# Attention with 32-row and 32-column products, a maximum by query and exponentials by key, on one core of Trainium2

### What is the reference?

```python
def _feature_map(x, fm_w, fm_b):
    z = jnp.einsum('nshd,ed->nshe', x, fm_w) + fm_b
    return jnp.concatenate([jnp.exp(z), jnp.exp(-z)], axis=-1)
...
v, k, q = (_feature_map(x, fm_w, fm_b) for x in (v, k, q))
scores = jnp.einsum('nqhd,nkhd->nhqk', q, k) / jnp.sqrt(jnp.float32(EMBED))
attn = jax.nn.softmax(scores, axis=-1)
out = jnp.einsum('nhql,nlhd->nqhd', attn, v)
out = out.reshape(N, S, HEADS * EXP_DIM)
return out @ fc_w.T + fc_b
...
x = x + jnp.tanh(g_xattn[0]) * _L0_xattn_ref(ctx_1024, ctx_1024, _layernorm(x, axis=-1), ...)
x = x + jnp.tanh(g_ffn[0]) * _L0_ffn_ref(_layernorm(x, axis=-1), ...)
```

### Which lines change?

All of the attention stage is rewritten.

- Scores are computed twice. By query (128 queries on partitions, 120 keys as columns, four groups at a time) only for the maximum, which VectorE takes with a minus sign; and by key (120 keys on partitions, 256 queries as columns) for the exponentials. Both use the unsplit float32 features of one head, 32 rows of the array for each product. The maximum is split in two by GpSimd, turned, and added to the scores by key with a further product of 32 rows.
- The exponentials come out with keys on partitions, so they aren't turned or copied. The value product uses the 32 features of a head as the array's columns, and four heads fill the 128 partitions of the result. A second product of 32 columns gathers the sums of all heads in one bank.
- VectorE inverts the sums at once for a batch; eight transfers for a batch write them to DRAM and read them back spread over the partitions; GpSimd multiplies by them.
- The output is by feature already, so it isn't turned, and the projection is in plain float32, 8 products for a batch where 24 of split parts were.
- The loop is written out: 22 iterations of four quarters, in which features of batch i+2, the maximum of batch i+1, the scores and values of batch i, and later steps of batches i-1 to i-3 are side by side. Products made before the first batch (the warm-up) go.

```diff
-            def scores(s, b, p):
-                u, g, t = UNITS * b + s, s % G, s // G
-                if not (isinstance(b, int) and u < 2):
-                    pe.wait_ge(shifted, u - 1)
...
-                for n, (q, k) in enumerate(((f_hi, k_hi), (f_hi, k_lo), (f_lo, k_hi))):
-                    ins = pe.matmul(score_ps[s % 2][:, 0:HG * KC], q[p][:, g, t * P:t * P + P], k[p][:, g, :],
-                                    start=(n == 0), stop=(n == 2))
...
-                for h in range(HG):
-                    ins = pe.transpose(probT_ps[s % 2][0:KC, h * P:h * P + P],
-                                       prob[s % 4][:, h * KC:h * KC + KC], ident[:, :])
...
-                    ins = pe.matmul(value_ps[s % 2][:, h * (EXP + 1):(h + 1) * (EXP + 1)],
-                                    probT[s % 2][:, h * P:h * P + P], v_one[p][:, HG * g + h, :],
+            def key_max(b, c, g):
+                t, f = c // 2, feat[b % NF]
+                for i, j in enumerate(PAIRS[c % 2]):
+                    rows = slice(EXP * j, EXP * j + EXP)
+                    ins = pe.matmul(max_ps[i][:, g * KC:g * KC + KC], f[rows, g, t * P:t * P + P], f[rows, g, N:],
                                     start=True, stop=True)
...
+            def score(b, q, half):
+                g, f = 2 * (q // 2) + half, feat[b % NF]
+                for i, j in enumerate(PAIRS[q % 2]):
+                    rows = slice(EXP * j, EXP * j + EXP)
+                    pe.matmul(score_ps[i][0:KC, half * N:half * N + N], f[rows, g, N:], f[rows, g, 0:N],
+                              start=True, stop=False)
+
+            def less_max(b, q, half):
+                g = 2 * (q // 2) + half
+                for i, j in enumerate(PAIRS[q % 2]):
+                    rows = slice(EXP * j, EXP * j + EXP)
+                    ins = pe.matmul(score_ps[i][0:KC, half * N:half * N + N], add_max[rows, g, :],
+                                    max_rows[b % 2][rows, :], start=False, stop=True)
...
+            def scores(i, c):
+                bm, bs, q = i + 1, (i if c > 0 else i - 1), (c - 1) % 4
...
+                    pe.wait_ge(max_taken, 2 * (4 * bm + c))
...
+                    pe.wait_ge(exp_done, 2 * (4 * bs + q))
+                for g in range(G):
+                    if there(bm):
+                        key_max(bm, c, g)
+                    if there(bs):
+                        if g % 2 == 0:
+                            score(bs, q, g // 2)
+                        else:
+                            less_max(bs, q, g // 2)
...
+            def values(b, h, half):
...
+                for j in range(HG):
+                    rows = slice(EXP * j, EXP * j + EXP)
+                    ins = pe.matmul(value_ps[rows, half * N:half * N + N], v[b % 2][:, g * P + EXP * j:g * P + EXP * j + EXP],
+                                    probT[h][:, j, half * N:half * N + N], start=True, stop=True)
...
+                for t in range(T):
+                    for j in range(HG):
+                        rows = slice(EXP * j, EXP * j + EXP)
+                        ins = pe.matmul(sum_ps[rows, 0:P], sum_into[:, T * g + t, :],
+                                        probT[h][:, j, half * N + t * P:half * N + t * P + P],
+                                        start=(g == 0 and t == 0), stop=(g == G - 1 and t == T - 1))
...
+            def project(b, t):
...
+                for g in range(G):
+                    ins = pe.matmul(bank_b[:, 0:D], attnT[b % 2][:, g, t * P:t * P + P], fc_w[:, g, :],
+                                    start=(g == 0), stop=(g == G - 1))
...
+            def take_max(b, c):
+                t = c // 2
+                dve.wait_ge(max_filled, 4 * b + c + 1)
...
+                for i, j in enumerate(PAIRS[c % 2]):
+                    dve.tensor_reduce(neg_max[t][:, j, :], max_ps[i][:, 0:G * KC].rearrange("p (g k) -> p g k", k=KC),
+                                      AX, ALU.max, negate=True).then_inc(max_taken, 1)
...
+            def exponents(b, q):
...
+                    act.activation(probT[h][:, j, :], score_ps[i][0:KC, :], ACT.Exp, scale=SCALE).then_inc(exp_done, 1)
...
+            def spread_recip(b):
+                sp.wait_ge(recip_done, b + 1)
...
+                for j in range(HG):
+                    sp.dma_start(recip_at[b % 4, j, :, :], recip[b % 2][EXP * j:EXP * j + T * G, :]
+                                 ).then_inc(recip_out, 16)
...
+                for j in range(HG):
+                    sp.dma_start(recip_rows[b % 2][EXP * j:EXP * j + EXP, :, :].rearrange("p g n -> p (g n)"),
+                                 recip_from[b % 4, j, :].partition_broadcast(EXP)).then_inc(recip_in[b % 2], 16)
```

More of the change, by code:

```diff
@@ L48, in take, with uses, there @@
         return tensor
[L64 to L113, removed]
+QUARTERS = range(4)
+ITERATIONS = range(-3, B + 3)
+A_ORDER = [("maxT", 1, 0, 0), ("cT", 0, 2, 0), ("z", 0, 2, 1), ("maxT", 0, 1, 2), ("z", 1, 2, 2), ("z", 2, 2, 2),
+           ("z", 3, 2, 3)]
+B_ORDER = [("v", 0, 0, 0), ("fc", 1, -3, 0), ("logits", 0, -3, 1), ("fc", 0, -2, 2), ("logits", 1, -3, 3)]
+V_ORDER = [("xnT", 0, 2, 0), ("x2T", 0, -3, 0), ("values", 1, -1, 1), ("x2T", 1, -3, 2), ("values", 0, 0, 3)]
+def uses(order):
+    table = {}
+    for i in ITERATIONS:
+        for step, part, offset, _ in order:
+            if 0 <= i + offset < B:
+                table[step, part, i + offset] = len(table)
+    return table
+A_USE, B_USE, V_USE = uses(A_ORDER), uses(B_ORDER), uses(V_ORDER)
+def there(b):
+    return 0 <= b < B
 def attention(nc, dram, keep, arena):
@@ L126, in attention @@
         ident, logits = keep["ident"], keep["logits"]
+        NX, NB, NF = 3, 6, 3
+        PAIRS = ((0, 1), (2, 3))
         block_w = sb("block_w", [P, 2, P])
@@ L231, in _ @@
         def _(sp):
[L232 to L240, removed]
@@ L303, in inv_std2, with add_bias @@
                 pool.tensor_tensor(rstd2[t][:, :], var_eps2[:, :], neg_half[:, 0:1], ALU.pow).then_inc(rstd2_done, 1)
[L305 to L308, removed]
+            def add_bias(b):
+                pool.wait_ge(x_loaded[b % NX], 32 * (b // NX + 1))
+                pool.wait_ge(dve_const, 3)
+                if b >= NB:
+                    pool.wait_ge(x1_done, T * (b - NB) + T)
@@ L309, in add_bias @@
                 for t in range(T):
-                    ins = pool.tensor_tensor(x_bias[p][:, t, :], x_in[p][:, t, :], fc_bias[:, :], ALU.add)
+                    ins = pool.tensor_tensor(x_bias[b % NB][:, t, :], x_in[b % NX][:, t, :], fc_bias[:, :], ALU.add)
                 ins.then_inc(x_bias_done, 1)
[L313 to L327, removed]
-            for i in range(2):
-                pool.tensor_tensor(fc_lo[:, 2 * i:2 * i + 2, :], fc_w[i][:, :, :],
-                                   fc_hi[:, 2 * i:2 * i + 2, :].bitcast(F32), ALU.subtract).then_inc(fc_lo_done, 1)
-            pool.wait_ge(dve_const, 3)
-            add_bias(0, 0)
-            def batch(b, p):
-                first, last = isinstance(b, int) and b == 0, isinstance(b, int) and b == B - 1
-                if not last:
-                    inv_std1(b + 1)
-                if not first:
-                    inv_std2(b - 1, 0)
-                    inv_std2(b - 1, 1)
-                if not last:
-                    for g in range(G):
-                        block_keys(b + 1, 1 - p, g)
-                    add_bias(b + 1, 1 - p)
@@ L346, in _, with split_max @@
-            over_batches(pool, batch)
-            for t in range(T):
-                inv_std2(B - 1, t)
+            def split_max(b, t):
+                n = T * b + t + 1
+                pool.wait_ge(max_taken, 8 * b + 4 * t + 4)
+                if b >= 1:
+                    pool.wait_ge(a_filled, A_USE["maxT", t, b - 1] + 1)
+                pool.tensor_copy(max_parts[t][:, :, 0:G].bitcast(F32R), neg_max[t][:, :, :]).then_inc(max_hi_done, 1)
+                pool.wait_ge(max_hi_done, n)
+                pool.tensor_tensor(max_parts[t][:, :, G:2 * G], neg_max[t][:, :, :], max_parts[t][:, :, 0:G],
+                                   ALU.subtract).then_inc(max_split, 1)
@@ new lines, in normalise @@
+            def normalise(b):
+                pool.wait_ge(recip_in[b % 2], 16 * HG * (b // 2 + 1))
+                if b >= 2:
+                    pool.wait_ge(b_filled, B_USE["fc", 1, b - 2] + 1)
+                for h in range(2):
+                    pool.wait_ge(v_emptied, V_USE["values", h, b] + 1)
+                    pool.tensor_tensor(attnT[b % 2][:, 2 * h:2 * h + 2, :], attn_raw[b % 2][:, 2 * h:2 * h + 2, :],
+                                       recip_rows[b % 2][:, 2 * h:2 * h + 2, :], ALU.mult).then_inc(normed, 1)
@@ new lines, in _ @@
+            for i in ITERATIONS:
+                for c in QUARTERS:
+                    if c == 0 and there(i - 2):
+                        normalise(i - 2)
+                    if c == 1:
+                        if there(i - 3):
```

(219 more changed lines are left out.)

518 lines of the change are left out of this document (180 added, 338 removed).

### What does the profiler show before the change?

The page is one execution under the profiler, slowest core; times in us unless marked ns, Lnnn a source line. Parts: engine busy times, 40 slices in busy tenths (PEclk is TensorE's granted clock), DMA queues, the critical chain, the costliest instruction groups (busy, mean ns, idle before and its releaser), DMA issues.

```text
span 1261.0 us, 24208 instructions
## 1 busy us (share of the span) xinstructions
PE 1176.4 (93%) x7920; PEld 1072.0 (85%) x7920; DVE 698.1 (55%) x1515; ACT 806.3 (64%) x1447; POOL 711.3 (56%) x653
## 2 busy tenths in 40 slices
PE   6999999999999432999999999999999999999996
PEld 5999999999999312999999999999999999999996
DVE  5999999999998485333333333333333333333332
ACT  5776777677776241666666666666666666666653
POOL 4554465445544015367567577577577577576543
PEclk8999999999999555999999999999999999999999
DMA  2011010111101103244444444344344354354333
GB/s 59 26 35 42 29 45 29 41 41 34 39 20 35 53 7 113 65 87 97 93 87 97 90 89 99 87 92 100 83 92 100 83 95 100 82 93 100 71 34 34
DMA packets 97464, 85.03 MB, mean 67 GB/s; under 512 B 10768, under 2 KB 93328, under 8 KB 97424
## 3 DMA queue, kind: packets, MB, share of 16 engines
q0 software_dynamic: 24576, 33.57, 16.9%
q1 hardware_dynamic: 72848, 50.97, 13.3%
HBM read 59.34 MB, written 25.17 MB: 67 GB/s over the span
## 4 chain that ended last, share of the span: by engine, by line
PE 55%; issue 4%; DVE 3%; POOL 2%; ACT 1%; DMA 0%; POOLq 0%; ACTq 0%
PE out_ps L1216 26%; PE hidden_ps L1208 26%; PE xT_ps L1195 2%; POOL out_x L913 1%; POOL x_rows L902 1%; POOL w_lo L894 0%; DVE top_at L1082 0%; DVE affinity L1084 0%; DVE top L1078 0%; DVE over_e_max L1046 0%; PE hidden_ps L1172 0%; ACT over_n_exp L957 0%; DVE over_e L1048 0%; PE xT_ps L1177 0%; DVE over_n L1067 0%
## 5 line engine op out<-in xcount | busy, mean ns | idle before, releaser
L1120 DVE TENSOR_TENSOR h_lo<-hidden,h_hi 128x512 fp32r<-128x512 f32 x256 | 194.8, 761 | 477.7 <-ACT h_hi L998 477.7
L993 ACT ACTIVATE hidden<-hidden_ps,consts_now 128x512 f32<-128x512 f32 x256 | 176.5, 690 | 209.3 <-PE hidden_ps L1208 205.7
L894 POOL TENSOR_TENSOR w_lo<-w_in,w_hi 128x512 fp32r<-128x512 f32 x128 | 181.6, 1492 | 223.8 <-ACT w_hi L945 223.4
L1216 PE MATMUL out_ps<-w_hi,h_lo 128*128 128x256 f32 x1024 | 290.2, 283 | 0.0
L1216 PE MATMUL out_ps<-w_hi,h_hi 128*128 128x256 f32 x1024 | 289.0, 282 | 0.9 <-DVE h_lo L1120 0.9
L1216 PE MATMUL out_ps<-w_lo,h_hi 128*128 128x256 f32 x1024 | 289.5, 283 | 0.0
L913 POOL DMA_INDIRECT out_x<-o_rows,slot_row x128 | 200.5, 1566 | 62.7 <-issue 33.8
L1208 PE MATMUL hidden_ps<-ex_hi,w_hi 128*128 128x512 f32 x512 | 208.5, 407 | 1.5 <-DVE ex_lo L1114 1.5
L1216 PEld LDWEIGHTS out_ps<-w_hi,h_hi 128*128 128x128 f32 x1024 | 194.9, 190 | 11.7 <-DVE h_lo L1120 1.3
L1216 PEld LDWEIGHTS out_ps<-w_lo,h_hi 128*128 128x128 f32 x1024 | 194.9, 190 | 10.1
L1208 PE MATMUL hidden_ps<-ex_lo,w_hi 128*128 128x512 f32 x512 | 201.9, 394 | 0.0
(11 more groups left out here) (171 smaller groups left out, 2111.1 us busy)
## 6 DMA issues: line engine op xcount, KB each, us to landing
w_in<-in_w SPq DMA_DIRECT2D x256, 128.0 KB, 2.3
x_in<-in_x SPq DMA_DIRECT2D x16, 256.0 KB, 2.9
out_x<-x_out SPq DMA_DIRECT2D x16, 256.0 KB, 2.2
x_scratch<-x SPq DMA_DIRECT2D x32, 128.0 KB, 1.9
b<-in_b SPq DMA_DIRECT2D x16, 128.0 KB, 2.9
x_rows<-x_scratch,slot_row POOLq DMA_INDIRECT x128, 2.8
out_x<-o_rows,slot_row POOLq DMA_INDIRECT x128, 3.8
ctx_in<-in_ctx SPq DMA_DIRECT2D x16, 120.0 KB, 2.7
```

What stands on the lines that cost most here:

```text
L894: pool.tensor_tensor(w_lo[odd][:, m, :], w_in[m % W_RING][:, :], w_hi[odd][:, m, :].bitcast(F32), ALU.subtract).then_inc(w_done, 1)
L993: act.activation(hidden[k % 2][:, :], hidden_ps[k % 2][:, :], ACT.Gelu_apprx_tanh, bias=consts_now[odd][:, r:r + 1]).then_inc(gelu_done, 1)
L1120: dve.tensor_tensor(h_lo[k % 4][:, :], hidden[k % 2][:, :], h_hi[k % 4][:, :].bitcast(F32), ALU.subtract).then_inc(h_done, 1)
L1216: ins = pe.matmul(out_ps[h][t // 2][:, (t % 2) * D:(t % 2) * D + D], x[k % 4][:, t * P:t * P + P], w[odd][:, m, D:2 * D], start=(m == 0 an ...
```

### How fast was the old version?

| what | before |
|---|---|
| time, median of 3 runs | 1263.0 us (1261.68 to 1263.58) |
| profiled execution, its own time | 1262.84 us |
| its span in the profile | 1261.0 us |
| TensorE (PE) busy, share of the span | 1176.4 us, 93% |
| VectorE (DVE) busy | 698.1 us, 55% |
| ScalarE (ACT) busy | 806.3 us, 64% |
| GpSimd (POOL) busy | 711.3 us, 56% |
| mean granted TensorE clock, share of full speed | 0.96 |
| instructions | 24208 |

### Faster or slower?

Change in run time: -4.8%.

The changed kernel takes 1203.2 us (median of 4 runs, 1199.95 to 1207.38) where the kernel before takes 1263.3 us beside it: 60 us or 4.8% less, ratio 0.9517 with a 95% interval of 0.9473 to 0.9562.

The account below looks back on a forecast made before the run. TensorE was taken to bound attention; 17.5 us for a batch saves 16 x 6.7, or 107 us, less about 20 us at start and end: 1263 - 87, about 1176 us. Predicted 1172 us, range 1110 to 1230.

Parts of the forecast that it names:

- The main cause: Attention stage: TensorE bounds it, and four parts of 32 rows or columns run side by side; 15 to 18 us a batch.
- the 12 to 13 of the forecast: VectorE and ScalarE in attention: both lose work and land near 12 to 13 us.
- The sum for a batch: TensorE in attention: 9.5 us small products, 3.6 projection, some 5 features and turns; 17.5 us with 1 to 2 of waits.
- the saving: Attention's 16 batches: 6.7 us less for each, 107 us in all.
- The unit prices: TensorE's small products, priced from the warm-up: 0.07 us per 128 float32 columns on 32 columns of the array.
- "182 products": TensorE in attention: products by the code in a batch before the change, about 24.2 us.
- "152": TensorE in attention: products left in a batch after the change, 112 of them on 32 rows or 32 columns.
- What start and end give back: Edges of attention: a longer start and end, with the last batch's sums through DRAM, cost about 20 us.
- The forecast's way to a slower kernel: Attention: parts don't overlap or waits halve the clock; about 28 us a batch, about 1340 us; slower had chance 0.11.

### Why was the prediction right in its direction, and 31 us too low?

The forecast was 1172 us, from 1110 to 1230, faster with 0.87. Measured: 1203.2 us, 4.8% faster than before.

**The main cause stands.** I had said that TensorE bounds attention, and that products on 32 rows or 32 columns work side by side, so that a batch would need less of it. A batch went from 24.80 to 19.16 us, 90 us over 16 batches, and PE stayed the busiest engine (144 of 150 us). That the gain needs parts side by side, and that the work taken out doesn't give it alone, was shown by undoing only the order: with the maximum and the scores on two row groups instead of four a batch took 22.6 us at full clock and the kernel 1287.5 us (some 29 us of that through half clock between); with the products of a head one after the other on the same 32 columns a batch took 24.24 us and the kernel 1281.9 us; with both a batch took 27.67 us and the kernel 1359.7 us. Either one alone makes the kernel slower than it was before the change (1263.3 us). The work taken out was needed as well, by the trace: VectorE had 23.1 us of work in a batch before and has 11.5 now, near the 12 to 13 of the forecast, and with 23.1 the step could have come down by 1.7 us at most. No run tried this alone.

**The sum for a batch failed.** The forecast listed 9.5 us for the 32-row and 32-column products, 3.6 for the projection and 5 for features and turns, called that "15 to 18 us", and took 17.5 with 1 to 2 us of waits. Its own terms give 18.1, and 19 to 20 with the waits. Measured: 5.2 + 3.9 = 9.1 us for the small parts, 3.4 for the projection, 6.7 for features, turns and logits with a 0.76 us wait among them, 19.16 in all. The terms were near, their sum was rounded down. That is 16 x 1.66 = 27 us too little. Against it, the forecast put the batch before at 24.2 us where it took 24.80, so the saving fell short by 17 us: 90 for 107. With the 15 us more that start and end gave back (below), this is the whole miss of its sum: 1176 us, where the profiled execution took 1207.4.

**The unit prices came out near by luck: two errors cancel.** I priced a product of 128 float32 columns on 32 columns at 0.07 us, from sixteen instructions in 1.08 us that the kernel before issues ahead of its first batch. Those are eight products of the code, at two instructions each, so a product took 0.135 us there; and these ran at half clock, since the first products at full clock come at 14.1 us. At full clock sixteen instructions, eight products, take 0.44 us, 0.055 us each. For the same reason "182 products" before and "152" after don't compare: the first counts each of the 32 value products twice. Counted once each, the code has 150 products for a batch before and 152 after, so their number did not fall at all. In instructions a batch has 186 before and about 260 after, and the time of one falls from 133 to 74 ns.

**What start and end give back was mis-sized: 35 us, not 20.** Shown by a run: until 62.6 us the changed kernel ran at half clock; with spare full-array products in the waits of the start it rose for good at about 32 us and the kernel took 1194.9 us, 8.3 us less. Read from the trace and not tried alone: 2.8 us in which the first split stands ready behind VectorE's wait for the weights, and 9.8 us from the last batch's inverse through DRAM to its projection. If both count in full, the rest is some 14 us, which was not taken apart; the staggering is the likely place (three iterations before the first scores and three after the last, with too little beside them to fill PE), but no run shows it.

**The forecast's way to a slower kernel** (parts that don't overlap in this order, or half clock: 28 us for a batch and 1340 us in all) is about what the kernel with both orders undone showed: 27.67 us and 1359.7 us.

### What carries over to other kernels?

Small products are worth more by their neighbours than by their number: put products on different 32-row or 32-column parts next to each other in the program, and compare orders, not counts. Price an instruction from a stretch at the same clock, and count instructions of the trace, not products of the code, since a plain float32 product is two. The projection shows it too: its 8 plain float32 products for a batch take 3.4 us, and the 24 products of split parts that they replaced took 3.1 (203.12 to 204.66 and 221.39 to 222.90 us in the kernel before). A deeper pipeline has its price at both ends; here 35 of the 90 us that the steps saved were given back there, and 8 of them came back when idle PE slots in the start were filled.

### What did the runs show of the hardware that was not expected?

- The order of products changed the granted clock in the middle of a stage. With the maximum and the scores on four row groups next to each other it stayed at 1.00; with the same products on two row groups its mean over 50 us was 0.86 to 0.97, though PE was busy 47.2 to 48.5 of 50 us. That took about 29 us beside the 55 us of the slower blocks. With the heads' products one after the other as well it fell too (0.95 from 70 to 420 us); with these alone it kept 1.00 from 60 to 400 us. Each is one run.
- In the start of the changed kernel's profiled execution PE was busy 40.6 of the first 62.6 us and stayed at half clock throughout; the clock rose for good some 2 us after the first values and sums. These products aren't what it takes: in the kernel with a head's products one after the other, whose program is the same up to the first values, it rose between 50.8 and 51.7 us, some 6 us before them (57.1). PE had been busy 30.3 of the first 51 us in both. So the same instructions can get full clock 11 us earlier or later; whether this is what spreads the changed kernel's runs over 7 us is not shown.
- The clock column of the windows reads 1.00 in that start, since the trace has no record of the clock before its first rise. The durations of one form at two places are the safer reading.
